# The last layer's row gather in a four-layer graph network: a straight line of 832 indirect transfers, written as loops of 16 with indices staged into a ring

### What does this kernel compute?

```python
xp = (x @ W).reshape(n, H, OUT)                  # H = 3, OUT = 128
alpha = a_src[row2] + a_dst[col2] + a_edge
...
attn = ex / denom[col2]                          # softmax over the edges of a node
msg = attn[:, :, None] * xp[row2]
agg = jax.ops.segment_sum(msg, col2, num_segments=n)
x_gat = agg.reshape(n, H * OUT) + gat_bias
y = x_gat @ lin_W + lin_b
h = x + y                                        # then a layer norm
```

### What does the change do?

The four index columns of a group no longer come straight from the resident index table `src_i`. The sync queue copies them into a ring slot of `idx`, the first four groups at the start and each later one right behind the row store that frees the slot; both transfers count on the same semaphore, so waits on it go in steps of 32. The gathers then have fixed addresses, and the 832 of them become three loops over turns (26, 2 and 24), split where the two other waits stood; the ring waits compare with registers. The scalar queue's read-back waits for the same semaphore at its new counts. In all, 212 small transfers are added. The missing-group path uses slot 0 of `idx`.

```diff
--- before.py
+++ after.py
@@ -69,8 +69,8 @@
     KT = 2
     QH = 25
     SB = RING * GE
-    SCANNED_AT = NG // 2
-    SUMMED_AT = NG // 2 + 2 * RING
+    SCANNED_AT = NIT // 2
+    SUMMED_AT = NIT // 2 + 2
     NC = RING * CH
     BC = NC // 2
     TB = 2
@@ -126,7 +126,7 @@
                   for i in range(RING)]
         onehot = sb("onehot", [P, RING, CH, W])
         weighted = sb("weighted", [P, RING, CH, HEADS, W])
-        idx = sb("idx", [P, CH], I32)
+        idx = sb("idx", [P, RING, CH], I32)
         ea = sb("ea", [P, RING, CH, EF])
         prod = sb("prod", [P, RING, CH, HEADS, EF])
         e_score = sb("e_score", [P, RING, CH, HEADS])
@@ -717,9 +717,14 @@
             load_rows(d2b, q_d, d2b.h)
 
 
+            def load_idx(g, i):
+                sp.dma_start(idx[:, i, :], src_i[:, bass.ds(CH * g, CH)]).then_inc(xe_stored[i], 16)
+
             def store_xe(g, i):
                 sp.dma_start(group_of(xe_d, g), slot_of(packed[i])).then_inc(xe_stored[i], 16)
 
+            for i in range(RING):
+                load_idx(i, i)
             for n in range(3):
                 sp.wait_ge(d2b.done, NP)
                 sp.dma_start(DI[n], dst_d[n:n + EP].rearrange("(p j) -> p j", p=P)).then_inc(scan_in, 16)
@@ -734,6 +739,7 @@
                 for i in range(RING):
                     sp.wait_ge(rows_landed[i], 16 * CH * (u + 1))
                     store_xe(RING * u + i, i)
+                    load_idx(RING * (u + 1) + i, i)
 
             def load_x3(q, u, s):
                 sp.dma_start(xb[:, s:s + 1, :, :], tiles_of(t3_d, q)).then_inc(pair_landed[s], 16)
@@ -816,7 +822,7 @@
                             pool.wait_ge(x_idx, pool.snap(turn, min_val=1, max_val=1 << 20))
                             pool.reg_add(turn, turn, 1)
                             for c in range(CH):
-                                gather_chunk(0, c, idx[:, c:c + 1], table, x_rows)
+                                gather_chunk(0, c, idx[:, 0, c:c + 1], table, x_rows)
 
 
             onehots = pool.alloc_register("pool_onehots")
@@ -902,16 +908,26 @@
                         in_offset=bass.IndirectOffsetOnAxis(ap=end_i[:, j:j + 1], axis=0),
                         bounds_check=EP - 1, oob_is_err=False).then_inc(wl_in[q % 2], 16)
 
-            for g in range(NG):
-                i = g % RING
-                if g >= RING:
-                    pool.wait_ge(xe_stored[i], 16 * (g // RING))
-                if g == SCANNED_AT:
-                    pool.wait_ge(scan_done, 1)
-                if g == SUMMED_AT:
-                    pool.wait_ge(group_summed, SUMMED(C3) + 2 * RING + 1)
-                for c in range(CH):
-                    gather_chunk(i, c, src_i[:, CH * g + c:CH * g + c + 1], t3_d, rows_landed[i])
+            freed = [pool.alloc_register(f"pool_freed{i}") for i in range(RING)]
+            for i in range(RING):
+                pool.reg_mov(freed[i], 16)
+
+            def gather(u):
+                for i in range(RING):
+                    pool.wait_ge(xe_stored[i], pool.snap(freed[i], min_val=1, max_val=1 << 20))
+                    pool.reg_add(freed[i], freed[i], 32)
+                    for c in range(CH):
+                        gather_chunk(i, c, idx[:, i, c:c + 1], t3_d, rows_landed[i])
+
+            with pool.Fori(0, SCANNED_AT) as u:
+                gather(u)
+            pool.wait_ge(scan_done, 1)
+            with pool.Fori(SCANNED_AT, SUMMED_AT) as u:
+                gather(u)
+            pool.wait_ge(group_summed, SUMMED(C3) + 2 * RING + 1)
+            with pool.Fori(SUMMED_AT, NIT) as u:
+                gather(u)
+
             missing_groups(t3_d)
 
             def shifted(q, s):
@@ -1173,7 +1189,7 @@
             act.wait_ge(scan_out, 32)
 
             def load_c3(g, u, i):
-                act.wait_ge(xe_stored[i], 16 * (u + 1))
+                act.wait_ge(xe_stored[i], 16 + 32 * (u + 1))
                 act.dma_start(rows3[i].rearrange("p (h c) f -> p h c f", c=CW).unsqueeze(1), group_of(xe_d, g)).then_inc(rows_loaded[i], 16)
                 act.dma_start(slot_of(att[:, i, :, :]), group_of(at_d, g)).then_inc(att_landed[i], 16)
 
@@ -1769,7 +1785,7 @@
                             if sums_too:
                                 v.tensor_copy(one_ea[:, :, 1:1 + EF], ea[:, 0, :, :]).then_inc(x_scored, 1)
                             else:
-                                v.tensor_copy(idx[:, :], src_i[:, bass.ds(CH * g, CH)]).then_inc(x_idx, 1)
+                                v.tensor_copy(idx[:, 0, :], src_i[:, bass.ds(CH * g, CH)]).then_inc(x_idx, 1)
                             with v.Fori(0, NK) as k:
                                 v.reg_add(extra, extra, 1)
                                 n = v.snap(extra, min_val=1, max_val=1 << 20)
```

### What does the profiler show before the change?

The page is one execution under the profiler, slowest core; times in us unless marked ns, Lnnn a source line. Parts: engine busy times, 40 slices in busy tenths (PEclk is TensorE's granted clock), DMA queues, the critical chain, the costliest instruction groups (busy, mean ns, idle before and its releaser), DMA issues. The chain is left out here.

```text
span 4084.3 us, 77923 instructions
## 1 busy us (share of the span) xinstructions
PE 2918.9 (71%) x20950; PEld 2257.2 (55%) x20951; DVE 2066.9 (51%) x6007; ACT 708.5 (17%) x1507; POOL 1487.5 (36%) x1626
## 2 busy tenths in 40 slices
PE   4887888878889974599986999322666506996345
PEld 2555555557567752377654777211666406995334
DVE  6777777742232246422213333335888795443147
ACT  2554555544200023100011000000000000000023
POOL 2333333311100002000032000457777787777765
PEclk9888888888799996799997999555878855555567
DMA  4655566531199931799624998115989827897531
GB/s 140 211 193 197 188 203 208 190 129 45 32 310 301 301 126 44 243 302 301 218 76 142 301 301 299 28 30 125 186 181 185 178 82 204 245 244 191 159 88 44
DMA packets 695606, 732.09 MB, mean 179 GB/s; under 512 B 283744, under 2 KB 523332, under 8 KB 688234
## 3 DMA queue, kind: packets, MB, share of 16 engines
q1 hardware_dynamic: 396266, 457.49, 35.0%
q10 hardware_dynamic: 252664, 202.70, 18.6%
q0 software_dynamic: 46624, 71.34, 7.7%
HBM read 551.05 MB, written 180.68 MB: 179 GB/s over the span
## 5 line engine op out<-in xcount | busy, mean ns | idle before, releaser
L1349 PE MATMUL ps<-slices,wide 128*128 128x304 f16 x7644 | 993.2, 293 | 50.7 <-DVE wide L1843 50.7
L805 POOL DMA_INDIRECT rows<-x_rows,src_i x832 | 865.0, 1040 | 267.5 <-issue 252.7
L1349 PEld LDWEIGHTS ps<-slices,wide 128*128 128x128 f16 x7644 | 749.9, 98 | 293.6 <-issue 42.2
L1859 DVE SCALAR_TENSOR_TENSOR wide<-ps,scale,wide 128x19 f32 x1248 | 297.1, 238 | 695.4 <-PE ps L1349 525.8
L1288 PE MATMUL ps<-weighted,slices 128*128 128x57 f32 x1664 | 376.5, 420 | 223.0 <-DVE wide L1746 118.2
L1288 PEld LDWEIGHTS ps<-weighted,slices 128*128 128x128 f32 x1664 | 362.0, 330 | 237.4 <-DVE wide L1746 129.6
L1547 PE MATMUL ps<-slices 128*128 128x75 bf16 x4992 | 278.2, 225 | 149.8 <-DVE slices L2116 114.4
L1547 PEld LDWEIGHTS ps<-slices 128*128 x4992 | 256.6, 114 | 171.3 <-issue 164.8
L796 POOL DMA_DIRECT2D x_rows<-yb x50 | 57.8, 1156 | 748.5 <-DVE yb L1881 731.3
L1264 PE MATMUL ps<-hT,slices 128*128 128x475 f16 (+1 forms) x832 | 231.0, 426 | 130.5 <-DVE hT L1698 130.5
L848 POOL CAST onehot_b<-onehot 128x76 bf16<-128x76 f32 x208 | 121.2, 583 | 512.3 <-DVE onehot L1685 512.3
(11 more groups left out here) (292 smaller groups left out, 3460.5 us busy)
## 6 DMA issues: line engine op xcount, KB each, us to landing
slices<-adjacency SPq DMA_DIRECT2D x546, 532.0 KB, 4.9
x_of_edges<-rows SPq DMA_DIRECT2D x208, 256.0 KB
slices<-x_of_edges ACTq DMA_DIRECT2D x208, 256.0 KB
rows<-in_edge_attr SPq DMA_DIRECT2D x207, 256.0 KB
adjacency<-wide ACTq DMA_DIRECT2D x26, 1862.0 KB, 7.1
adjacency<-slices ACTq DMA_DIRECT2D x26, 1862.0 KB, 7.2
slices<-src_low ACTq DMA_DIRECT2D x52, 512.0 KB
rows<-x_rows,src_i POOLq DMA_INDIRECT x832
```

What stands on the lines that cost most here:

```text
L805: pool.indirect_dma_start(out=packed[i][:, c, :], out_offset=None, in_=table, in_offset=bass.IndirectOffsetOnAxis(ap=rows_of, axis=0)).the ...
L1349: mm = pe.matmul(ps_d[b], high_low[:, part, QS * s + q, :], slices[:, s, :, AW * q:AW * (q + 1)], start=(s == 0 and q == 0 and part == 0), ...
L1859: v.scalar_tensor_tensor(acc, ps_d[b][:, W * n:W * (n + 1)], scale[:, 1:2], acc, ALU.mult, ALU.add).then_inc(win_added, 1)
```

### How fast was the old version?

| | |
|---|---|
| median of 3 runs | 4087.46 us (4086.80 to 4088.56) |
| profiled execution: time, span | 4085.97 us, 4084.3 us |
| PE / DVE / ACT / POOL busy | 2918.9 / 2066.9 / 708.5 / 1487.5 us |
| the gathers (POOL, x832): busy | 865.0 us, 1040 ns mean |
| idle just before them | 267.5 us, of which 252.7 us "issue" |
| first and last gather start | 2792.2 and 3916.9 us |
| DMA, mean over the span | 179 GB/s |

### Did it help?

Run time stayed within half a per cent, up by 0.42%.

The change made the kernel slower: 4104.42 us (median of 14 runs, 4093.47 to 4114.08) against 4087.13 us for the kernel before, run alternately with it (14 runs, 4078.76 to 4098.40). The ratio is 1.0042, with a 95% interval of 1.0030 to 1.0053: about 17 us.

The account below looks back on a forecast made before the run. The prediction took GpSimd's gathers to pace the last layer. It added about 8 us for loop turns (15.6 us less 7.7 us of slack) and 2 us at the tail, giving 4097 us, range 4086 to 4132.

Parts of the forecast that it names:

- the gather path bounds the layer: Last layer: GpSimd paces it from first gather to last, 0.94 us per 128-row gather, next starting 0.30 us later.
- a turn of the loop costs 0.3 us: GpSimd's gather loops: 0.3 us per turn, 52 turns, 15.6 us, less 7.7 us of slack: about 8 us.
- The 7.7 us that GpSimd had waited for the softmax scans: GpSimd's wait at 3375.24 in the last layer: slack of 7.7 us, subtracted from the turns' 15.6 us.
- The existing loop on the same engine: GpSimd loop with such waits: shows no gap where it turns, but behind ordinary operations of 0.85 us.
- The constant 0.30 us gap: Between GpSimd's gathers, with or without a semaphore wait: taken to suggest that gathers overlap less with issue.
- the index transfer does not stall a slot: Index ring: store read back 7.6 us after the last gather began; a slot is needed again after 16.2 us.
- the extra transfer costs 2 us at the tail: After the last group, the attention side also waits for the index transfer: about 2 us on the path to the end.
- The strongest way to the other side: Gather loops: sequencer hides the whole turn, only the tail's 2 us remain, 4089 us; chance 0.4 for within 0.2%.
- the sum of 4097 us: Whole kernel: 8 us for loop turns plus 2 us for the tail, so 4097 us; chance 0.54 for slower.

### Why was the prediction right in its number and wrong in its reason?

**The main cause.** The kernel became 17 us slower (ratio 1.0042, interval 1.0030 to 1.0053) because the index ring is larger than the tile that it replaced and pushed the tiles behind it 32 bytes up, so that the node-row tiles, which the sync queue loads, no longer begin at multiples of 64 bytes. With all the new work in place but the ring allocated last, the ratio was 1.0004; with the ring padded so that the tiles moved by 64 bytes, 1.0002; with only the node-row tiles put back at 64, 1.0005. The kernel before with only those tiles off by 32 bytes was slower by 1.0019 (1.0007 to 1.0031), and with all the tiles of the change moved, but none of its work, by 1.0023 (1.0008 to 1.0037). With all the tiles moved and the index transfers in, but no loops, it was 1.0035 (1.0019 to 1.0051).

**That the gather path bounds the layer, with a pace of 0.94 us and a gap of 0.30 us.** Right, and unchanged: 1124.7 us from the first to the last gather before, 1125.3 us after. But 0.94 us is the usual gather and not the mean, which was 1.04 us before and 1.05 us after; in both traces one gather took over 19 us.

**That a turn of the loop costs 0.3 us, about 8 us in all.** This is the step that failed. Four register waits, four additions and a branch cost nothing: in 831 gaps between gathers, two were longer than 0.31 us, by some 0.3 us together. The second half of the gathers, 26 turns and so 7.8 us by this term, took 540.7 us against 541.7 us before. The 7.7 us that GpSimd had waited for the softmax scans, which the sum set against the turns, did vanish, but into longer gathers (first half 584.6 us against 583.0 us). The existing loop on the same engine, which turned behind operations of 0.85 us without a gap, was the right analogue. The constant 0.30 us gap was taken as a sign that a gather does not overlap with the sequencer's work; it is there with and without that work, so it says nothing of the kind. With the loops taken out again but index ring and addresses left as in the change, the kernel stayed slow, at 1.0035.

**That the index transfer does not stall a slot.** Right. GpSimd names it 41 times as the last releaser, never with more than the usual 0.3 us.

**That the extra transfer costs 2 us at the tail.** Not seen: the last group was read back 6.97 us after the last gather began, 7.58 us before the change, and GpSimd took up the node tiles 15.15 us after that gather against 15.18 us. The time from the last gather to the end was 167.4 us before and 169.9 us after, but over all eight traces it was 167.4 to 172.2 us, and the two longest (172.2 and 171.6 us) belong to kernels that have moved tiles and none of the new work. So the 2.5 us can't be put down to the transfer.

**The strongest way to the other side, 4089 us with the turns hidden.** For the work of the change this was the correct account: ratios of 1.0002 to 1.0005 with the node rows aligned. That the sum of 4097 us came near the measured 4104 us, and on the right side, was luck: its two terms, 8 us for the loop turns and 2 us for the tail, were not there, and the cost that was there had no term.

**What the prediction left out.** It looked at operations, waits and transfers, and did not ask what the line that declares the tile does. Already the two first traces point there: 17.7 of 20.8 us lie ahead of the first gather, with the same 13,879 matmuls and VectorE's busy time equal to within 0.4 us. Of these 17.7 us, 7.9 had arisen by 860 us, ahead of the first load of node rows, and came back in no other trace with moved tiles; 8.4 arose from 860 to 1946 us, and there each of the four traces with the node rows off alignment is longer, by 6.1 to 12.1 us, than those with aligned ones that were taken with it.

**How 32 bytes become microseconds.** In the first dense layer 0.7 to 0.8% of the 512-byte packets on the sync queue took 30 ns or more when the node rows were aligned, and 7.9 to 9.1% when they were not. A load of 250 rows then spread over 1.63 us from its first packet to its last end, 1.57 us before (means of the layer's 50 loads); the other traces show 1.56 and 1.56 against 1.52 us on one chip and 1.63 against 1.58 and 1.60 us on another. If all 50 were waited for, that would be some 3 us, an estimate. TensorE waits eleven times for these rows, 30.0 us in all before and 32.9 us after the change. The stretch grew from 198.7 to 202.7 us; of that, the time at a granted clock of 0.5 (1.2 GHz in place of 2.4 GHz) grew from 54.5 to 57.5 us and the rest from 144.2 to 145.2 us. The Trainium skill says, in "TensorE: Matmul & The Clock Gate", What's actually happening, that the lower clock is TensorE's default and activity lifts it; the traces agree in that, of the traces taken together, those with the node rows off alignment have both the longer waits for `ub` and more time at 1.2 GHz. That the one brings about the other is argued and not shown.

**What stays open.** Slower packets do not always cost: the same loads from about 2010 to 2200 us show 11.7% slow packets after the change against 0.8% before, and the stage (between two VectorE instructions, at 2049.3 and 2256.0 us before) took 206.8 us against 206.7 us. Whether the node rows carry all of the loss is not settled either: 1.0019 alone against 1.0042 for the change, with intervals that overlap only just; with them back, at most 1.0016 is left. Nor do the runs tell apart the six node-row tiles.

### What carries over to other kernels?

A change of a tile's size is a change of the address of every tile behind it: before putting a small difference down to the new work, allocate the new buffer last, or pad it to the alignment of before, and time that. When two traces differ, cut both at the first instruction that the change touches; what differs ahead of it can't be the new work, though part of it can be the scatter of a single trace (7.9 of 17.7 us here). And where an engine's gaps between operations are the same with and without a wait, a loop's register work may fit in unseen: look for a loop that the engine already runs.

### What did the runs show of the hardware?

Tiles of node rows beginning 32 bytes past a multiple of 64 made some of the 512-byte packets loaded into them slower (99th percentile 38 ns against 27 ns), and the kernel by 0.19% when only these tiles were put off alignment. The 4,096-byte packets of the stores, which read the node-row tile `yb`, show no clear step (mean 221.1 to 228.5 ns aligned, 227.5 to 229.1 ns not). The Trainium skill, in "DMA: Bandwidth & Descriptors", How a descriptor splits into AXI transactions, tells of steps of 256 bytes on the side that is read: a descriptor that starts off one begins its first transaction below its start. Here the moved tiles are written by the loads, and the runs do not show such a step: in the kernel before `xb` began 192 bytes past a multiple of 256 and `ub` at one, with the ring of 96 bytes `xb` at one and `ub` 64 past, and in both the 99th percentile of all these packets was 27 ns; the time stayed too (1.0002). Of the starts that were tried, only those 32 bytes past a multiple of 64 cost.

On GpSimd, a loop turn of 16 indirect gathers, with four waits on register values, fitted unseen into the gather's usual period of 1.25 us. Writing 48 gather instructions in place of 832 gained nothing either: with the ring allocated last the looped kernel ran at 1.0004.
